# Two-layer max-aggregating graph network: who fetches the last node columns of each edge pass

**Profile.** One profiled execution on the slowest core, in us unless ns is written; L12 is line 12 of the kernel. 1 busy time (PEld: TensorE's weight loads), 2 busy tenths in 40 slices (PEclk: granted clock), 3 DMA queues, 4 the chain that ended last, 5 costly groups with the idle time before them and its releaser, 6 DMA issues.

```text
span 7674.8 us, 163386 instructions
## 1 busy us (share of the span) xinstructions
PE 3937.7 (51%) x13800; PEld 2628.7 (34%) x13800; DVE 4772.7 (62%) x33848; ACT 6533.6 (85%) x65142; POOL 5470.7 (71%) x5795
## 2 busy tenths in 40 slices
PE   5555555555555555555644445454445454545443
PEld 4333333333333333333532223332323232323233
DVE  6777766667666766677446655555555555555553
ACT  5898988988989888889579888888888888888882
POOL 5777777777777777777477777777677777677765
PEclk9676777777767677676566666666666666666665
DMA  3333333333333333333233333333333333333333
GB/s 114 101 93 101 96 98 100 91 99 100 91 100 93 98 100 95 96 99 92 73 83 101 101 101 93 101 93 99 90 98 97 92 99 90 98 90 99 90 94 89
DMA packets 438444, 734.32 MB, mean 96 GB/s; under 512 B 268129, under 2 KB 281013, under 8 KB 405189
## 3 DMA queue, kind: packets, MB, share of 16 engines
q0 software_dynamic: 183840, 282.75, 17.7%
q1 hardware_dynamic: 243592, 423.22, 17.1%
q10 hardware_dynamic: 9756, 17.95, 0.7%
HBM read 401.44 MB, written 322.05 MB: 94 GB/s over the span
## 4 chain that ended last, share of the span: by engine, by line
ACT 61%; issue 13%; ACTq 9%; POOL 6%; DVE 6%; PE 3%; DVEq 1%; DMA 1%; POOLq 0%; SPq 0%
ACT pick_t L285 59%; ACTq L276 9%; POOL rows L445 4%; DVE pick_t L285 3%; POOL node_in L477 2%; DVE run L1034 2%; ACT attr_t L772 1%; DVEq L276 1%; PE bank L606 1%; DVE hot L1008 1%; PE bank L609 1%; PE bank L522 1%; ACT attr_t L774 0%; ACT attr_t L775 0%; PE bank L616 0%
## 5 line engine op out<-in xcount | busy, mean ns | idle before, releaser
L285 ACT COPY pick_t<-feat_t 96x1 f32 x64000 | 6212.1, 187 | 698.8 <-issue 650.7
L445 POOL DMA_INDIRECT rows<-msg_table,ids x5541 | 5240.4, 946 | 1956.9 <-issue 1675.5
L606 PE MATMUL bank<-w_blocks,attr_t 128*128 128x384 f32 (+1 forms) x3500 | 1849.4, 619 | 2063.6 <-DVE run L1034 1640.7
L285 DVE COPY pick_t<-feat_t 96x1 f32 x26752 | 1905.5, 141 | 1452.4 <-issue 1444.6
L1034 DVE SCALAR_TENSOR_TENSOR run<-run,pen,bank 128x96 f32<-128x96 f32 x6250 | 1965.4, 314 | 995.2 <-PE bank L616 512.4
L606 PEld LDWEIGHTS bank<-w_blocks,attr_t 128*128 128x128 f32 (+1 forms) x3500 | 822.6, 256 | 2629.1 <-DVE run L1034 1789.4
L609 PE MATMUL bank<-rows,ident 128*128 128x384 f32 (+2 forms) x3000 | 1425.7, 564 | 0.0
L609 PEld LDWEIGHTS bank<-rows,ident 128*128 128x128 f32 x3000 | 741.9, 247 | 615.5 <-issue 392.4
L567 PE MATMUL spare_bank<-hot 128*125 128x100 bf16 x3125 | 363.0, 308 | 984.1 <-DVE hot L1008 984.1
L567 PEld LDWEIGHTS spare_bank<-hot 128*125 128x125 bf16 x3125 | 342.6, 228 | 1028.8 <-DVE hot L1008 1028.8
L616 PE MATMUL bank<-w_msg,pick_t 96*128 96x96 f32 x1418 | 354.0, 352 | 503.1 <-ACT pick_t L285 503.1
(11 more groups left out here) (98 smaller groups left out, 941.9 us busy)
## 6 DMA issues: line engine op xcount, KB each, us to landing
run_rows<-run SPq DMA_DIRECT2D x248, 1200.0 KB
attr<-in_edge_attr SPq DMA_DIRECT2D x250, 400.0 KB, 4.7
rows<-msg_table,ids POOLq DMA_INDIRECT x5541, 2.5
msg_table<-msg_out ACTq DMA_DIRECT2D x40, 234.4 KB
out<-msg_out ACTq DMA_DIRECT2D x20, 234.4 KB
rows<-in_x SPq DMA_DIRECT2D x20, 210.0 KB
msg_out<-in_x SPq DMA_DIRECT2D x20, 210.0 KB
ids<-in_src SPq DMA_DIRECT2D x250, 12.5 KB
```

The costliest lines, as they stand in the source:

```text
L285: ins = copy(pick_t[:, c, to:to + 1], feat_bytes[:, bass.ds(address - feat_at, 4)].bitcast(F32))
L445: pool.indirect_dma_start(out=rows[:, c, t * D:(t + 1) * D], out_offset=None, in_=table, in_offset=bass.IndirectOffsetOnAxis(ap=ids[:, c, ...
L606: pe.matmul(to, attr_t[0:n * DE, c, g * P:(g + 1) * P], w_blocks[layer][0:n * DE, 0:n * D], start=True, stop=False)
```

**Old kernel.**

- time, median of three (lowest to highest): 7679.55 us (7671.68 to 7683.21)
- the profiled execution, its time / its span: 7676.54 us / 7674.8 us
- ScalarE busy: 6533.6 us, 85%
- POOL busy: 5470.7 us, 71%
- VectorE busy: 4772.7 us, 62%
- TensorE busy (matmul): 3937.7 us, 51%
- chain that ended last: ScalarE's picks (L285): 59% of the span
- the same chain: POOL's gathers (L445) / VectorE's picks (L285) / VectorE's steps (L1034): 4% / 3% / 2%

**Computes.**

```python
def conv(x, src, dst, edge_attr, W_msg, W_edge, W_root, b):
    msg = x[src] @ W_msg + edge_attr @ W_edge
    agg = jax.ops.segment_max(msg, dst, num_segments=x.shape[0])
    agg = jnp.where(jnp.isneginf(agg), 0.0, agg)
    return agg + x @ W_root + b

h  = jnp.maximum(layernorm(x), 0.0)
c1 = leaky_relu(conv(h,  src, dst, edge_attr, W1_msg, W1_edge, W1_root, b1))
c2 = leaky_relu(conv(c1, src, dst, edge_attr, W2_msg, W2_edge, W2_root, b2))
return x + c2
```

**Patch.** In the last step of each pass (chunks 123 and 124) POOL gathers all 25 columns. ScalarE and VectorE copy nothing there, the lists of addresses for those two chunks are not loaded, and TensorE takes all columns through the identity matmul. The loop before is the same.

```diff
--- before.py
+++ after.py
@@ -324,11 +324,13 @@
                     wait_slot(sp, pool_normed, NR * (it - 1) + b + 1)
                     load_x(x_in[:, b, :], it, b)
 
-            def ids_loads(ph, i, c):
+            def ids_loads(ph, i, c, picked=True):
 
                 k = RING * i + c
                 wait_slot(sp, ph.gathered[c], 16 * ph.tg[c] * i)
                 sp.dma_start(ids[:, c, :], src_chunks[:, k, :]).then_inc(ph.ids_loaded[c], 16)
+                if not picked:
+                    return
 
                 if ph.by_act[c]:
                     wait_slot(sp, ph.picked_by_act, turns(ph.by_act, i - 1, c))
@@ -353,15 +355,15 @@
             def edge_pass(ph):
                 for c in range(RING):
                     attr_loads(ph, 0, c)
-                def step(i, slots):
+                def step(i, slots, last=False):
                     for c in range(slots):
-                        ids_loads(ph, i, c)
+                        ids_loads(ph, i, c, picked=not last)
                         attr_loads(ph, i, c)
                         edge_store(ph, i - 1, c)
 
                 with sp.Fori(1, FULL) as i:
                     step(i, RING)
-                step(FULL, LEFT)
+                step(FULL, LEFT, last=True)
                 for c in range(LEFT, RING):
                     edge_store(ph, FULL - 1, c)
                 for c in range(LAST):
@@ -441,7 +443,7 @@
 
                         wait_slot(pool, ph.msg_ready, NQ * (RING * (i - 1) + c + 1))
                         apart(pool)
-                        for t in range(ph.tg[c]):
+                        for t in range(T if last else ph.tg[c]):
                             pool.indirect_dma_start(
                                 out=rows[:, c, t * D:(t + 1) * D], out_offset=None, in_=table,
                                 in_offset=bass.IndirectOffsetOnAxis(ap=ids[:, c, t:t + 1], axis=0),
@@ -591,9 +593,9 @@
 
                         pe.wait_ge(ph.copied, 3 * (k + 1))
                         one_by_one = last and c == LAST
-                        tg = ph.tg[c]
+                        tg = T if last else ph.tg[c]
                         if not one_by_one:
-                            pe.wait_ge(ph.gathered[c], 16 * tg * (i + 1))
+                            pe.wait_ge(ph.gathered[c], 16 * (ph.tg[c] * i + tg))
                         for g, (t, n) in enumerate(QUADS):
                             if one_by_one and layer == 0 and g == HISTOGRAM_LAST:
                                 histogram(k)
@@ -782,7 +784,7 @@
                         wait_slot(act, ph.columns, T * (k - RING + 1))
                         act.copy(pen[:, c, :], penalty[:, bass.ds(T * k, T)]).then_inc(ph.pen_ready, 1)
 
-                        if ph.by_act[c]:
+                        if ph.by_act[c] and not last:
 
                             wait_slot(act, ph.msg_ready, NQ * (k - RING + 1))
                             act.wait_ge(ph.picks_loaded[c], 16 * (i + 1))
@@ -1021,7 +1023,7 @@
                             g, s = t // 4, t % 4
                             if layer == 0 and t == 4 * hots_at:
                                 one_hots(k)
-                            if t == 0 and ph.by_dve[c]:
+                            if t == 0 and ph.by_dve[c] and not last:
 
                                 dve.wait_ge(ph.picks_loaded[c], 16 * (i + 1))
                                 apart(dve)
```

**Estimate beforehand.** ScalarE's row copies were taken to set the steady pace, with the last two chunks of each pass waiting for copies. From 7679.5 us, 30 us in pass 2 and 23 us in pass 1 came off: 7626 us, range 7608 to 7650.

**Effect.** New time over old: 0.9964, so close to no change.

The changed kernel takes 7652.98 us (median of seven, 7646.48 to 7657.45) against 7679.55 us before (7671.68 to 7693.25): a ratio of 0.9964, 95% interval 0.9952 to 0.9975. It is 26.6 us faster, half of the 53 us that were forecast. The profiled execution took 7655.53 us, its span is 7653.8 us, 21.0 us less than before.

A forecast was written before the change was run, and what follows sets the result against it.

The forecast's parts named there:

- the last two chunks wait for the copies of ScalarE and VectorE: End of each pass: removing this wait ends VectorE's steps 32 us earlier in pass 2 and saves 23 us in pass 1.
- VectorE's steps set the pace: Pass 2's tail: after chunk 123's first group, only 50 steps of 0.36 us, 18.1 us, and about a microsecond of handovers remain.
- POOL's six more gathers are off the path: Each pass's end: six gathers of 1.25 us cost 7.5 us, while POOL idles 58.60 us before pass 2's seam gather.
- the stores of the last two chunks: End of pass 2: the two chunks' 1.2 MB stores follow closely, taking 2 us off the 32 us gain, leaving 30 us.
- TensorE might stay at its lower clock through the tail: Tails: 2.6 us a group against 1.44 us for VectorE's four steps; gain then about 34 us, ending at 7645; no separate chance.
- the sum: Whole kernel: 7679.5 us less 30 us in pass 2 and 23 us in pass 1 gives 7626 us.
- the strongest way to the other side: Both unchanged loops: code lying elsewhere loses 0.25 us on each of 246 chunks, ending near 7690; no separate chance given.
- all outcomes without a clear gain: Whole kernel's time: within 0.2% of before, chance 0.04, or slower, chance 0.03.

**Why the gain was half of the forecast.**

The main cause: the two tails gave back 56 us as intended, but the 578 instructions that left ScalarE's program with the copies of pass 1's last two chunks moved pass 2's loop to a place of the instruction stream where ScalarE stands idle for 2.2 us at the start of each of the 40 iterations in place of 1.1, with two instruction packets (8,192 bytes of code each) just ahead of its first copy in place of one. The loop took 31.6 us longer. Shown by four runs. With 66 idle instructions put into ScalarE's program ahead of that loop, which leave it 512 = 2 x 256 instructions from its place in the kernel before, the changed kernel took 7623.9 us, close to the forecast 7626; with 256 of them, which leave it 322 away, it took 7647.0; with 34 put into VectorE's program instead, 7651.5. And 190 put into ScalarE's program of the kernel before, with all its work as it was, made that kernel 28 us slower, 7708.09.

Point by point:

- That the last two chunks wait for the copies of ScalarE and VectorE, and that without these VectorE's steps set the pace: right. In pass 2 the 50 steps end 18.6 us after the first group of matmuls; 19.1 had been forecast (50.8 before). In pass 1 it is 26.4 us against a forecast 27.0 (50.3 before).
- That POOL's six more gathers are off the path: right. They cost 1.25 us each, and POOL still stands idle for 18.44 us ahead of the seam gather of pass 2.
- That the stores of the last two chunks, now close together, cost 2 us: too much. The seam gather, which needs them, starts 3.5 us after the last step in place of 2.8, so 0.7 us at most.
- That TensorE might stay at its lower clock through the tail and cut the gain to 34 us: in pass 2 it did not. From 7487 us to 7504 us the granted clock was 1.00, the level of 2.4 GHz; in the 17 us before, in which TensorE was busy for 13, it was 0.53, nearly all of it at the level of 1.2 GHz. The first pair of matmuls of 384 columns in the tail took 1.49 us, the later ones 0.81 a pair, and VectorE paused for 0.15 us only. In pass 1's tail, from 3687 to 3714 us, it was 0.87.
- The step that failed: the sum counted nothing for the two loops, whose body is unchanged. That loops may lose 0.25 us a chunk because their code lies elsewhere was named as the strongest way to the other side, but as something that falls on all 246 chunks of both loops at once and ends near 7690, and all outcomes without a clear gain had 7 chances in 100 together. It fell on one of the two loops, at 0.27 us a chunk: pass 1's loop lies ahead of all removed instructions and changed by 4.1 us over its whole length, which isn't clear of what single executions differ by; pass 2's lies behind 578 of them and went from 29.19 to 29.46 us a chunk. With 56 gained, 31.6 lost in pass 2's loop and about 4 in pass 1's, the span falls by 21.0.

How a wait that grows by 1.1 us becomes 0.8 us an iteration (31.6 us in 40) can be read from the trace. The idle time before the first copy grows from 1.1 to 2.2 us and the next one, before the first pick, from 1.5 to 3.1 us; but the waits after the first 8, 16 and 24 picks, 1.8 us together, shrink to 0.3, so that the first chunk of an iteration takes the same 29.7 us. The second gains 0.2 us, and the third, which ends with the doubled wait, loses 1.0.

The Trainium skill's page Runtime: NRT & Kernel Launch, section Instruction fetch mechanics, says that instructions are refilled in blocks of 256 and that "A taken branch whose target isn't in the current 2-page window forces a DMA fetch of the target page before execution can continue". The runs agree: each iteration of ScalarE's loop of 897 instructions begins with a wait and a packet ahead of it, and 256 added instructions leave the pace as it is. The same section holds the cost of crossing a block to be mostly hidden. The 1.1 us with one packet and 2.2 us with two are paid at the jump back, on the engine that sets the pace.

What stays open: that the place of the loop decides is shown. That the wait is for the packets is read from their time and number; no row names them as what ended it, and in the kernel before the packet's transfer is over about 1.3 us before the copy starts. Only two places of the loop in pass 2 were tried, if they are counted by 256 instructions, and why one of them has a second packet ahead of the first copy is not known.

**What to carry to other kernels.**

When instructions are taken out of the program of the engine that sets the pace, every loop behind them moves in its instruction stream, and a long loop can pay at its jump back according to where it lies: here 31.6 us of a gain of 56. After such a change compare the pace of the untouched loops in both traces, by one copy that each iteration makes, before judging the change itself; if one has moved, idle instructions ahead of it that restore its place, here 66 for the 578 removed, tell in one run whether it is the place of the code; another number need not, as 256 did nothing. The idle time of the engine in question, and not the page's count of instruction packets, shows which engine pays.

**What the runs showed of the hardware.**

A loop of 897 instructions on ScalarE waited 1.1 us at each start, with one instruction packet of 8,192 bytes just ahead, or 2.2 us, with two, depending on its place in the instruction stream alone; 66 semaphore increments ahead of it made 7652.98 us into 7623.9, more than the whole change had gained. The profile puts most of such a wait down to the semaphore that the first instruction names (here VectorE's steps, 40.1 of 43.5 us before and 56.1 of 86.6 us after), although that had been met at least 37 us before.
